# Another slice order in the passes, and batch 0's attention spread over the slices of the head

### What does this kernel compute?

```python
x = L0_attn_x
xn = _layernorm(x, axis=-1)
s = _L0_attn_ref(xn, Wq, Wk, Wv, Wo)            # 16 heads, causal softmax
g = _silu(_L0_ffn_ref(xn, w_gate, c_fc, c_proj)) # 8 experts, top 2, capacity 512 over all tokens
x = x + s * g
xn = _layernorm(x, axis=-1)
s = _L1_attn_ref(xn, ...)                        # convolutions, delta rule in chunks of 32, moving average
g = _silu(_L1_ffn_ref(xn, ...))                  # 2 layers of local attention (window 64) with feed-forward
x = x + s * g
```

### What was edited?

Both tables of the order get other numbers; nothing else is changed. The sums stay as they were: 93 A slices in a pass, 43 in the head's slices. Before, 30 of these 43 stand ahead of head slice 12 and 13 ahead of the slices behind it. After, one stands ahead of each of the slices 12, 13 and 14, then 5, 3, 15, 4, 1, 10 and 1 ahead of the slices 15 to 21. The one ahead of slice 43 stays.

```diff
         A_LEAD = 76
-        A_AHEAD = (17, 0, 3, 1, 0, 0, 1, 0, 0, 2, 2, 1, 0, 2, 1, 0, 0, 0, 1, 2, 2, 1, 2, 2, 1, 2, 1, 2, 1, 3, 3, 0, 1, 1,
-                   1, 1, 1, 1, 3, 0, 3, 1, 1, 2, 2, 0, 1, 0, 1, 0, 1, 1, 2, 2, 1, 2, 2, 0, 2, 1, 1, 1, 0, 1, 1, 1, 0, 1)
-
-        HEAD_AHEAD = (0, 0, 0, 0, 0, 0, 0, 0, 0, 0, 0, 0, 30, 4, 1, 1, 1, 0, 1, 0, 4, 0, 0, 0, 0, 0, 0, 0, 0, 0, 0, 0, 0, 0,
+        A_AHEAD = (17, 0, 2, 1, 0, 0, 0, 0, 0, 4, 2, 0, 2, 0, 1, 0, 0, 0, 2, 2, 2, 1, 2, 1, 2, 1, 2, 2, 1, 6, 3, 0, 1, 1,
+                   1, 1, 2, 3, 1, 2, 1, 2, 1, 1, 1, 1, 0, 5, 1, 0, 1, 0, 1, 2, 0, 4, 0, 0, 0, 0, 0, 1, 1, 1, 0, 0, 1, 0)
+
+        HEAD_AHEAD = (0, 0, 0, 0, 0, 0, 0, 0, 0, 0, 0, 0, 1, 1, 1, 5, 3, 15, 4, 1, 10, 1, 0, 0, 0, 0, 0, 0, 0, 0, 0, 0, 0, 0,
                       0, 0, 0, 0, 0, 0, 0, 0, 0, 1, 0)
```

### Where does the old version spend its time?

The page is one execution under the profiler, slowest core; times in us unless marked ns, Lnnn a source line. Parts: engine busy times, 40 slices in busy tenths (PEclk is TensorE's granted clock), DMA queues, the critical chain, the costliest instruction groups (busy, mean ns, idle before and its releaser), DMA issues.

```text
span 2685.8 us, 51244 instructions
## 1 busy us (share of the span) xinstructions
PE 2100.3 (78%) x20756; PEld 1194.5 (44%) x20756; DVE 1356.4 (51%) x3137; ACT 1427.9 (53%) x3634; POOL 530.7 (20%) x597
## 2 busy tenths in 40 slices
PE   4559477988789787988789787987788877978767
PEld 3114253446344553446345543445344544445334
DVE  5533436453645446453645556554646465553452
ACT  1642227672577437672576537672676447662433
POOL 1711122110402022110402022210503041200230
PEclk9579668987799878987799878988799878986887
DMA  9172020000200020000200020000200020000000
GB/s 279 44 209 88 15 49 1 2 1 18 48 2 1 13 53 2 2 1 18 48 3 1 13 53 2 2 5 14 47 2 1 14 52 2 2 8 11 1 1 4
DMA packets 98249, 75.93 MB, mean 28 GB/s; under 512 B 44579, under 2 KB 87932, under 8 KB 95966
## 3 DMA queue, kind: packets, MB, share of 16 engines
q1 hardware_dynamic: 93918, 66.35, 9.8%
q0 software_dynamic: 4096, 6.32, 1.4%
HBM read 41.55 MB, written 33.16 MB: 28 GB/s over the span
## 4 chain that ended last, share of the span: by engine, by line
PE 47%; ACT 16%; DVE 16%; issue 8%; POOL 6%; SPq 4%; DMA 2%; POOLq 0%; DVEq 0%; ACTq 0%
PE PS L1245 5%; ACT work_a L780 5%; PE PS L579 4%; PE PS L1382 4%; ACT area_b L1476 4%; POOL area_b L1685 4%; PE PS L1280 3%; PE PS L1353 3%; PE PS L1395 2%; POOL area_b L1693 2%; PE PS L682 2%; PE PS L589 2%; PE PS L496 2%; DVE work_a L904 2%; PE PS L555 2%
## 5 line engine op out<-in xcount | busy, mean ns | idle before, releaser
L780 ACT ACTIVATE work_a<-PS,work_a 128x512 bf16<-128x512 f32 (+3 forms) x512 | 263.5, 534 | 96.1 <-DVE work_a L904 95.4
L1685 POOL TENSOR_TENSOR area_b<-area_b,tables 128x256 f32<-128x256 f32 x256 | 209.5, 838 | 409.6 <-DVE area_b L1572 409.6
L1476 ACT ACTIVATE area_b<-PS,neg_max 128x192 f32<-128x192 f32 (+1 forms) x512 | 201.7, 422 | 112.0 <-DVE neg_max L1612 86.7
L904 DVE TENSOR_REDUCE work_a<-PS 128x2 f32<-128x1024 f32 (+3 forms) x256 | 199.8, 819 | 99.7 <-PE PS L531 99.7
L797 ACT ACTIVATE work_a<-PS 128x1024 f32<-128x1024 f32 (+1 forms) x192 | 169.3, 882 | 116.5 <-PE PS L561 115.3
L1245 PE MATMUL PS<-wqkv,area_b 128*128 128x512 f32 x384 | 204.7, 661 | 12.7 <-DVE area_b L1572 11.4
L579 PE MATMUL PS<-work_a 128*64 128x512 f32 (+3 forms) x1024 | 188.2, 473 | 0.0
L1280 PE MATMUL PS<-area_b 64*128 64x192 f32 (+1 forms) x1024 | 149.0, 424 | 47.0 <-ACT shiftT L1462 26.9
L1699 POOL TENSOR_TENSOR rstd_b<-var_eps_b,minus_half 128x4 f32<-128x4 f32 x16 | 16.4, 1024 | 782.9 <-DVE var_eps_b L123 782.9
L1492 ACT ACTIVATE area_b<-PS 128x768 f32<-128x768 f32 (+1 forms) x128 | 97.2, 759 | 98.2 <-PE PS L1323 98.1
L1280 PEld LDWEIGHTS PS<-area_b 64*128 64x128 f32 x1024 | 100.0, 246 | 88.6 <-ACT shiftT L1462 31.6
(11 more groups left out here) (321 smaller groups left out, 4299.0 us busy)
## 6 DMA issues: line engine op xcount, KB each, us to landing
work_a<-stack_d SPq DMA_DIRECT2D x32, 512.0 KB, 9.8
stack_d<-area_b SPq DMA_DIRECT2D x48, 192.0 KB, 3.1
stack_d<-area_b SPq DMA_DIRECT2D x32, 128.0 KB, 2.5
area_b<-in_L_attn_x_dram SPq DMA_DIRECT2D x4, 512.0 KB, 5.5
slots_in<-work_a SPq DMA_DIRECT2D x8, 256.0 KB, 4.3
stack_d<-work_a SPq DMA_DIRECT2D x4, 512.0 KB, 6.8
work_a<-xnT_d SPq DMA_DIRECT2D x8, 256.0 KB, 2.9
work_a<-in_L_attn_x_dram SPq DMA_DIRECT2D x8, 256.0 KB, 14.3
```

The lines of the kernel that those rows point to most:

```text
L780: nc.scalar.activation(dump0[:, n % 2 * T:n % 2 * T + (i + 1) * P], PS[:, a:a + (i + 1) * P], ACT.Exp, bias=neg_max0[:, k:k + 1], accum_ou ...
L904: nc.vector.reduce_max(neg_max0[:, 2 * g * NT + i:(2 * g + 2) * NT:NT], at[:, :, Q_AT[i]:Q_AT[i] + (i + 1) * P], AX_X, negate=True).then_i ...
L1476: nc.scalar.activation(dump2[:, n % 4 * 256:n % 4 * 256 + w], PS[:, a:a + w], ACT.Exp, bias=neg_max2[:, k:k + 1], accum_out=sums2[:, k:k + ...
L1685: nc.gpsimd.tensor_tensor(to[:, n, :, r, :], src[:, n, :, 1 - r, :], table(2 * n + 1, t)[:, 32 * r:32 * r + 32].unsqueeze(1).to_broadcast( ...
```

### How fast was the old version?

| | |
|---|---|
| median of 3 | 2689.38 us (2687.41 to 2690.75) |
| profiled execution | 2687.95 us, span 2685.8 us |
| busy share of the span | PE 78%, DVE 51%, ACT 53%, POOL 20% |
| granted clock of TensorE, mean of the span | 0.843 |
| head until the experts' first matmuls | about 0 to 202 us |
| first pass begins | 378 us |

### Faster or slower?

Run time went down by 3.7%.

The kernel takes 2586.40 us (median of 10 runs, 2577.64 to 2598.22) against 2686.39 us of the kernel before (10 runs, 2675.52 to 2694.62). The ratio is 0.9631, 95% interval 0.9609 to 0.9654. The profiled execution has a span of 2592.5 us against 2685.8 us.

The account below looks back on a forecast made before the run. The prediction took the head as bound by waiting, TensorE idle about half of 60 to 200 us. 12 us of transfers plus 8 us at the end gave 20 us, the passes zero: 2670 us, 8 in 10 between 2648 and 2692.

Parts of the forecast that it names:

- The head's part: In the head, batch writes start before attention: 12 us of transfers plus 8 us at the end leave the path, 20 us.
- The passes' part: In the passes, attention and delta slices move by up to seven places: taken as zero, 2 us per pass either way.
- The first term: In the head, about 2.4 us of stack_d transfer leaves the path for each of five batches, 12 us.
- The risk that the prediction named: In seven full passes, bunched delta slices leave latency uncovered: 4 us each, 28 us, ending at 2697 us; slower 0.14.

### Why the prediction had the right sign and a fifth of the gain

The prediction said 2670 us, 8 in 10 between 2648 and 2692; measured are 2586.40 us against 2686.39 us. It forecast a gain in the head and none in the passes. The head's part held. The passes' part failed.

**The head: right in mechanism, a little small.** The prediction took 12 us from the transfers that write the split q and k to `stack_d` and would leave the path, and 8 us from TensorE's idle time ahead of the experts, 20 us. With the new head alone the kernel took 26.9 us less than the kernel before, and the first pass began 27.0 us earlier in the changed one. In the kernel before, ScalarE's waits for these transfers were 16.6 us, five of them, and TensorE's wait for the experts' rows 8.8 us; both are gone. The first term was taken too small: it counted the transfer itself, 2.4 us five times, where the whole wait was 3.3 us on average.

**The passes: the step that failed.** The prediction put the new order of the passes at nothing: TensorE was busy 250.75 of 310 us, "so an order can win or lose only in the idle fifth; I take it as zero, with 2 us per pass either way". Measured: 289.6 us a pass instead of 299.7, 10.1 us a pass on average, 70.8 us in seven, three quarters of the gain. Two things were wrong in it.

First, an average busy share says nothing of a stretch in which two chains meet. Main cause: in the kernel before, the delta rule of the next batch begins too late in the pass, so that its waits and its last blocks fall on the second layer's last context copies, output projection and feed-forward. The new order starts it earlier: the projections and convolutions stand at the second layer's fourth score slice instead of its first transposed slice, and the chunk solve begins 222.7 us into the pass instead of 235.1. That the early start is what wins is shown by two kernels made from the changed one, in which the chunk solve and the last blocks stand where the kernel before has them: with the projections, convolutions and first key products early the kernel took 2630.79 us, with them late as before 2709.05 us, 11.1 us a pass between them. In the late one, as in the kernel before, VectorE waits 4.5 us a pass (4.3 before) for the transfer that feeds the solve, the context copies wait behind it, and TensorE idles 4.5 us (4.7 before) in front of the output projection; in the changed kernel both are 0.0. Of the 11.1 us, 5.1 are TensorE's idle time ahead of the output projection and the projection's longer run, and three more table loads a pass are at most 3.8; the rest is open.

Once the chain is early, its last four blocks of small matmuls can fill the layer norm's gap instead of standing between the feed-forward matmuls. Putting these four slices back alone cost 28 us by the ratios to the kernel before (2620.24 us), 4.1 us a pass. Moving them and the solve ahead by one or two places in the kernel before, without the early start, made it 1% slower (2712.84 us): TensorE then waits 11.5 us a pass for the solve's result that the first block needs.

Second, busy time is no constant. The same 20756 matmuls kept TensorE busy for 2100.3 us before and 2050.8 us after. In the second layer's feed-forward, in one pass, TensorE was busy for 33.21 of 35 us at a granted clock of 0.71, and now for 21.56 of 23 us at 1.00. There was no idle fifth to win in there, and 12 us were won, 9.2 on the mean of the seven passes. But a smaller busy time is not by itself a gain: with the five slices of projections and convolutions spread over five places TensorE was busy for only 2058.0 us, and that kernel took 2708.70 us.

**The risk that the prediction named came out the other way round.** It feared that the bunch of five delta slices, the projections and convolutions, would cost time. With these five spread over the slices around them the kernel took 2708.70 us, 122 us more than the changed one. The bunch holds one score slice up by some 16 us (19.1 us against 3.0 for the same slice in the last pass, which has no such company); spread, it holds five up, for 16 us more a pass, of which six more table loads can be 7.7 us. The bunch is not what gained, though: with the bunch kept whole but five slices later, and the rest of the delta rule late as before, the kernel took 2709.05 us.

What stays open: from the first layer's attention result to the second layer's first score maximum it takes 79.1 us, before 70.3; that this is the price of the attention slices that moved ahead is not shown, as they were not moved alone. With the projections and all that follows them late as before, the new order is 6.5 us a pass worse than the old; the early start gives this back and more. And how much of the gain is the granted clock's is not known. In the kernel before, the clock was at half for 20.5 us between the second layer's attention result and its output in four of the seven passes, and for 7 to 10 us in the other three; that stretch took 35 us in the four and 30 in the three, in one and the same order. Why the clock falls in one order and not in another was not tested by itself.

### What carries over to other kernels?

Where several streams share engines that go through one list in order, look for the longest chain with transfers and small dependent steps, and start it so early that each of its transfers has landed before an engine comes to wait for it: a wait that one engine takes in its order is paid by whatever stands behind it. Judge an order by the stretch, not by the busy share of a pass: compare the times of marks such as the last score, the attention result and the layer's output with the same marks where the other stream is absent, here in the last pass. And before a change of order is counted as zero, count how many times it repeats: here some 10 us came seven times.

### What did the runs show of the hardware?

TensorE's granted clock differs between two orders of the same work, and between passes of one order. In the kernel before, in the third pass, the granted clock was 0.54 from 1245 to 1262 us, at 1.2 GHz for most of that time, while the engine was busy for all of the 17 us; before that it had stood idle for 3.56 us ahead of the second layer's output projection and twice for 0.78 us around the layer norm. Busy us (instructions) of PE, PEld, DVE, ACT and POOL, granted clock, DMA share and GB/s of this stretch:

```profile
1245.00:1262.00 17.00, 17.00 (x144) 10.56 (x141) 3.59 (x5) 1.96 (x3) 0.00 (x0) 0.54 0.01 2
```

One block of 128 small matmuls (L682) took 7.56 us there, 4.5 to 4.9 us in three other passes of the same kernel, and 4.43 us at the full clock after the change. The Trainium skill, in "TensorE: Matmul & The Clock Gate", section "Part 1: The HAM clock gate", says that a clock gate passes half or all of the pulses, by how busy the engine was; the granted clock in these traces has these two levels too.

ScalarE's tables: after a Silu, the Ln of the score sums and the Exp of the next scores each load a table in the kernel before, until the load that the kernel places by hand. Its timeline (start us, us, engine, line, operation, tiles, count):

```profile
1169.68 1.28 ACT L1458 ACT_TABLE_LOAD   x1
1170.97 0.21 ACT L1458 ACTIVATE log_sums<-sums 128x16 f32<-128x16 f32 x1
1171.21 1.28 ACT L1476 ACT_TABLE_LOAD   x1
1172.50 0.37 ACT L1476 ACTIVATE area_b<-PS,neg_max 128x128 f32<-128x128 f32 x1
```

The Trainium skill, in "ScalarE: Activation LUTs", section "Table sets: the hidden batching unit", counts one load for ln followed by exp, as one set has both. Here there are two, 1.28 us each, so the measurement decides: after a Silu, Ln and Exp each bring a load of their own, and behind the load placed by hand they alternate without one. At the Ln and Exp of the q and k norms (L1440, L1442) the kernel before has no load and the kernel after, where a Silu stands ahead of some of them, 28. Where a Silu stands in the order thus decides how many loads follow it: 123 to 165 in the kernels here.
